# The 1x1 map of a convolution as one product of four rows and transposed views, in place of twelve products with standing views

### What is the reference?

```python
x = x + conv(_ln_c(x), ...)                 # x: (4, 64, 64, 128)
    r  = relu(batchnorm(x @ Wr + br))       # Wr: 128 x 32
    w  = r @ Ws + bs                        # Ws: 32 x 144, nine weights for each of 16 groups
    xi = x @ Wi + bi                        # Wi: 128 x 128
    xp = pad(xi, 1 point on each side)      # zeros around the mapped image
    patches = stack of 9 shifted views of xp, reshaped (B, H, W, G, F // G, 9)
    out = sum(w * patches, axis=-1)
t = t + ffn(_ln_t(t), ..., edge_index)      # 524288 edges, softmax per target, 4 experts
```

### Which lines change?

The map of the four rows becomes one product of 512 columns, with `wi` standing, into the bank that held the transposed input. ScalarE adds the bias, one number for each partition, and writes the mapped rows to a new buffer `xiT` with zeroed margins. For each row TensorE then transposes three shifted views of `xiT` into the bank from which ScalarE writes `xi`, as before. The bias and mask tensors, their splitting into bf16 parts and their transfers at the start are gone; the products with `ws` now stand ahead of the rows of the map, which wait for `xiT`. Some semaphores are merged.

```diff
+        xiT = sb("xiT", [C, ROWS, P + 4], F32, early)
...
-            sp.wait_ge(ident_zero, 3)
-            for to, of in bias_params():
-                put(to, of, bias_loaded)
             load_xa(0, 1, 1)
-            sp.wait_ge(bias_split, 1)
-            for k in range(3):
-                put(valid9[3 * k:3 * k + 3], valid_b, bias_placed)
-                put(bi9[3 * k:3 * k + 3], bi_parts[k], bias_placed)
...
                 pe.matmul(bank[1][0:CR, :], wr[:, :], xnT[:, u, :, 2:P + 2],
                           start=TR, stop=TR).then_inc(r_psum, 1)
-
-                for r in range(ROWS):
-                    po = bank[4 + r % 2]
-                    if some(ROWS * i + r - 1):
-                        pe.wait_ge(xi_ready, ROWS * i + r - 1)
-                    pe.matmul(po[:, 0:3 * C], valid9[:, :], bi9[:, :], start=TR, stop=FA)
-                    for j in range(3):
-                        last = pe.matmul(po[:, j * C:(j + 1) * C], xnT[:, u, r, 2 * j:2 * j + P], wi[:, :],
-                                         start=FA, stop=j == 2)
-                    last.then_inc(xi_psum, 1)
+                pe.matmul(bank[0][:, :], wi[:, :], xnT[:, u, :, 2:P + 2], start=TR, stop=TR).then_inc(mapped, 1)
 
                 pe.wait_ge(rT_ready, i + 1)
...
                 last.then_inc(w_psum, 1)
+
+                pe.wait_ge(mapped_ready, i + 1)
+                for r in range(ROWS):
+                    po = bank[4 + r % 2]
+                    if some(ROWS * i + r - 1):
+                        pe.wait_ge(xi_ready, ROWS * i + r - 1)
+                    for j in range(3):
+                        last = pe.transpose(po[:, j * C:(j + 1) * C], xiT[:, r, 2 * j:2 * j + P], ident[:, :])
+                    last.then_inc(xi_psum, 1)
...
             pe.wait_ge(bn_ready, 2)
-            pe.wait_ge(bias_placed, 16 * 6)
             conv_products(0, 0)
...
                                scale=bn[:, 5:6]).then_inc(rT_ready, 1)
+                act.wait_ge(mapped, i + 1)
+                act.activation(xiT[:, :, 2:P + 2], bank[0][:, :].rearrange("p (r t) -> p r t", t=P),
+                               ACT.Identity, bias=bic[:, 0:1]).then_inc(mapped_ready, 1)
                 for r in range(ROWS):
                     act.wait_ge(xi_psum, ROWS * i + r + 1)
...
-            dve.wait_ge(bias_loaded, 16 * len(bias_params()))
-            dve.tensor_copy(valid_b, valid[:, :, :].rearrange("p x a -> p (x a)"))
-            left = bi3
-            for k in range(3):
-                last = dve.tensor_copy(bi_parts[k], left)
-                flush()
-                if k < 2:
-                    dve.tensor_tensor(bi_left, left, bi_parts[k], ALU.subtract)
-                    left = bi_left
-                    flush()
-            last.then_inc(bias_split, 1)
             dve.wait_ge(params_loaded, 16 * len(params()))
...
                 dve.memset(xnT[:, :, :, side:side + 2], 0.0)
+                dve.memset(xiT[:, :, side:side + 2], 0.0)
```

More of the change, by code:

```diff
@@ L80 @@
 WIN = 1280
-CONSTS = 8
+CONSTS = 7
 ROUNDS = -(-max(EDGES) // WIN) + 1
@@ L148, in metaformer_block @@
         wi = sb("wi", [C, C])
-        valid = sb("valid", [3, NX, 2])
-        valid9 = sb("valid9", [9, NX * 2], BF16)
-        bi9 = sb("bi9", [9, 3 * C], BF16)
+        bic = sb("bic", [C, 1])
         bn = sb("bn", [CR, 8])
@@ L252, in metaformer_block @@
         stage_bufs = [tmp_a[:, k * STAGE:(k + 1) * STAGE] for k in (0, 1)]
[L254 to L259, removed]
         early.close()
@@ L330, in metaformer_block @@
         (ident_zero, consts_made, dst_loaded, src_loaded, params_loaded, small_ready,
-         bn_root, bn_ready, zeros_made, zeros_stored, bias_loaded, bias_split, bias_placed, late_loaded) = sems(
+         bn_root, bn_ready, zeros_made, zeros_stored, bias_split, bias_placed, late_loaded) = sems(
             "ident_zero consts_made dst_loaded src_loaded params_loaded small_ready "
-            "bn_root bn_ready zeros_made zeros_stored bias_loaded bias_split bias_placed late_loaded")
+            "bn_root bn_ready zeros_made zeros_stored bias_split bias_placed late_loaded")
         (phase_sorted, flipped, act_placed, keys_final, keys_stored, levels_stored,
@@ L346, in metaformer_block @@
          w_psum, w_ready, conv_done, root2, scaled2, normed2, turned2, tnT_ready,
-         node_psum, node_ready) = sems(
+         node_psum, node_ready, mapped, mapped_ready) = sems(
             "stats1 root1 scaled1 normed1 turned1 xnT_ready r_psum rT_ready xi_psum xi_ready "
             "w_psum w_ready conv_done root2 scaled2 normed2 turned2 tnT_ready "
-            "node_psum node_ready")
+            "node_psum node_ready mapped mapped_ready")
         xa_in, xb_in, x2_out, tnT_out = (sems(f"{n}0 {n}1") for n in
@@ L353, in metaformer_block @@
         (node_stored, node_back, last_in, ends_ready, total_in, ends_turned, sinks_turned, counted,
-         prev_zero, sources_ready, wide_counted, scat_placed,
-         grid_ready, starts_scattered) = sems(
+         sources_ready, wide_counted, scat_placed,
+         starts_scattered) = sems(
             "node_stored node_back last_in ends_ready total_in ends_turned sinks_turned counted "
-            "prev_zero sources_ready wide_counted scat_placed "
-            "grid_ready starts_scattered")
+            "sources_ready wide_counted scat_placed "
+            "starts_scattered")
         rows_in, adw_in = (sems(f"{n}0 {n}1 {n}2 {n}3") for n in ("rows_in", "adw_in"))
@@ L368, in metaformer_block @@
         agg_got = [sem(f"agg_got{q}") for q in range(ROUTES)]
-        (ones_ready, own_scored, own_weighed, joined, join_weighed, agg_var, agg_root, top_ready, top_weighed,
+        (own_scored, own_weighed, joined, join_weighed, agg_var, agg_root, top_ready, top_weighed,
          hid_psum, hid_ready, y_psum, y_taken, y_scaled, routed, mixed) = sems(
-            "ones_ready own_scored own_weighed joined join_weighed agg_var agg_root top_ready top_weighed "
+            "own_scored own_weighed joined join_weighed agg_var agg_root top_ready top_weighed "
             "hid_psum hid_ready y_psum y_taken y_scaled routed mixed")
@@ L463, in params @@
                 (wr[:, :], Wr), (ws[0:CR, :], Ws), (ws[CR:CR + 1, :], bs.unsqueeze(0)), (wi[:, :], Wi),
-                (wgat[:, 0:HE], W_gat),
+                (wgat[:, 0:HE], W_gat), (bic[:, :], bi.unsqueeze(1)),
                 (att[:, 0], att_src.rearrange("h e -> (h e)").partition_broadcast(P)),
@@ L467, in params @@
             ]
-        def bias_params():
-            return [(bi3[j:j + 1, j * C:(j + 1) * C], bi.unsqueeze(0)) for j in range(3)]
         def late_params():
@@ L617, in _ @@
                 put(tnT_d[PAIRS * CHUNKS + u], tnT[:, u], tnT_out[u])
-            sp.wait_ge(bias_split, 2)
+            sp.wait_ge(bias_split, 1)
             for k in range(3):
@@ L656, in _ @@
             sp.wait_ge(keys_stored, 32)
-            sp.wait_ge(prev_zero, 1)
+            sp.wait_ge(small_ready, 3)
             for k in (0, 1):
@@ L775, in _ @@
             pool.memset(ident[:, :], 0.0).then_inc(ident_zero, 1)
-            pool.memset(valid[:, :, :], 1.0).then_inc(ident_zero, 1)
-            pool.memset(bi3, 0.0).then_inc(ident_zero, 1)
             pool.iota(part[:, :], pattern=[[0, 1]], base=0, channel_multiplier=1).then_inc(consts_made, 1)
@@ L786, in _ @@
             pool.iota(nearest_i[:, :], pattern=[[1, NEAR]], base=0, channel_multiplier=0).then_inc(consts_made, 1)
-            pool.wait_ge(ident_zero, 3)
+            pool.wait_ge(ident_zero, 1)
             pool.affine_select(out=ident[:, :], in_=ident[:, :], compare_op=ALU.not_equal, fill=1.0,
                                base=0, pattern=[[-1, P]], channel_multiplier=1).then_inc(consts_made, 1)
[L791 to L797, removed]
             pool.wait_ge(zeros_made, 1)
@@ L1018, in _ @@
             pe.wait_ge(late_loaded, 16 * len(late_params()))
-            pe.wait_ge(ones_ready, 1)
-            pe.wait_ge(bias_placed, 16 * 9)
+            pe.wait_ge(small_ready, 3)
+            pe.wait_ge(bias_placed, 16 * 3)
             def exchange(n):
@@ L1081, in _ @@
             act.wait_ge(params_loaded, 16 * len(params()))
-            act.wait_ge(small_ready, 1)
+            act.wait_ge(small_ready, 3)
             act.activation(bn[:, 5:6], bn[:, 4:5], ACT.Sqrt, bias=eps[0:CR, 2:3]).then_inc(bn_root, 1)
@@ L1340, in _ @@
                 dve.memset(most[:, l:l + 1], float(EDGES[l]))
-            dve.memset(keyb[:, 0, 0:1], 0).then_inc(prev_zero, 1)
+            dve.memset(keyb[:, 0, 0:1], 0).then_inc(small_ready, 1)
             for k in (0, 1):
@@ L1344, in _ @@
                 dve.tensor_scalar(edge_target[:, k], edge_target[:, k], SRC_BITS, None, ALU.logical_shift_left)
-            dve.memset(ones[:, :], 1.0).then_inc(ones_ready, 1)
+            dve.memset(ones[:, :], 1.0).then_inc(small_ready, 1)
             flush()
```

(13 more changed lines are left out.)

### What does the profiler show before the change?

One profiled execution on the slowest core, in us unless ns is written; L12 is line 12 of the kernel. 1 busy time (PEld: TensorE's weight loads), 2 busy tenths in 40 slices (PEclk: granted clock), 3 DMA queues, 4 the chain that ended last, 5 costly groups with the idle time before them and its releaser, 6 DMA issues.

```text
span 2793.6 us, 22244 instructions
## 1 busy us (share of the span) xinstructions
PE 1006.5 (36%) x4867; PEld 678.1 (24%) x4867; DVE 2192.0 (78%) x4223; ACT 779.9 (28%) x1624; POOL 1263.3 (45%) x1234
## 2 busy tenths in 40 slices
PE   6777777399711100893455523350000000000000
PEld 3554555266411100562333312230000000000000
DVE  5899898999999989999899898996644313832888
ACT  3555554244311100342333422231100000000443
POOL 0000000000000045777777777777777777736740
PEclk8777666599855555996777767675555555555555
DMA  2222323992100021231322323114212122343686
GB/s 58 66 71 76 76 70 112 377 109 78 57 0 0 0 21 24 69 84 38 54 54 57 47 38 58 27 42 61 37 20 24 21 19 15 45 44 83 193 253 216
DMA packets 257720, 195.08 MB, mean 70 GB/s; under 512 B 101592, under 2 KB 207445, under 8 KB 257239
## 3 DMA queue, kind: packets, MB, share of 16 engines
q1 hardware_dynamic: 189766, 114.21, 18.1%
q0 software_dynamic: 44544, 37.27, 8.6%
q10 hardware_dynamic: 23314, 42.60, 4.6%
HBM read 94.51 MB, written 99.73 MB: 70 GB/s over the span
## 4 chain that ended last, share of the span: by engine, by line
POOL 39%; DVE 22%; issue 15%; DVEq 11%; PE 6%; DMA 4%; ACT 2%; ACTq 0%; POOLq 0%; SPq 0%
POOL sb_rows_g L809 36%; DVE sb_xi L1714 4%; DVE sb_xi L1707 3%; PE bank L965 2%; DVE sb_inv L1414 2%; DVEq L1723 2%; DVE sb_hid_y L1549 2%; DVEq L1445 2%; DVEq L1435 2%; DVE sb_stats L1387 1%; DVE sb_xi L1762 1%; DVE sb_xi L1739 1%; DVE sb_y_new L2295 1%; POOL sb_agg L809 1%; DMA out_x<-sb_y_new 1%
## 5 line engine op out<-in xcount | busy, mean ns | idle before, releaser
L809 POOL DMA_INDIRECT sb_rows_g<-scr_node,sb_srcs x1024 | 1055.3, 1031 | 312.1 <-issue 311.8
L1714 DVE TENSOR_TENSOR sb_xi<-sb_xi 128x128 f32<-128x128 f32 (+4 forms) x744 | 374.0, 568 | 26.9 <-ACT sb_xi L1202 16.1
L1031 PE MATMUL bank<-sb_ident,sb_xi 128*128 128x128 f32 x448 | 94.9, 388 | 520.6 <-DVE sb_xi L1714 283.0
L1052 PE MATMUL bank<-sb_w,sb_hid_y 128*128 128x128 f32 x2048 | 262.6, 281 | 0.0
L1042 PE MATMUL bank<-sb_tnT_in,sb_w 128*128 128x512 f32 x512 | 232.7, 607 | 58.5 <-DVE sb_sinks L1914 33.1
L1052 PEld LDWEIGHTS bank<-sb_w,sb_hid_y 128*128 128x128 f32 x2048 | 238.2, 191 | 29.0 <-issue 29.0
L809 POOL DMA_INDIRECT sb_hid_y<-scr_level,sb_row_at x8 | 7.8, 974 | 511.3 <-DVE sb_row_at L1473 509.2
L1707 DVE TENSOR_TENSOR sb_xi<-sb_xi 128x768 f32<-128x768 f32 (+3 forms) x232 | 219.3, 945 | 14.8 <-issue 1.3
L1225 ACT ACTIVATE sb_hid_y<-bank,sb_b1c 128x512 f32<-128x512 f32 x256 | 164.4, 690 | 227.4 <-PE bank L1042 225.0
L805 POOL DMA_DIRECT2D scr_adst_at_starts<-sb_zeros x1 | 1.0, 1002 | 487.0 <-DMA sb_xi<-in_L_ffn_edge_index 487.0
L1708 DVE TENSOR_TENSOR sb_xi<-sb_xi 128x768 f32<-128x768 f32 (+3 forms) x232 | 218.4, 941 | 0.0
(11 more groups left out here) (346 smaller groups left out, 2194.6 us busy)
## 6 DMA issues: line engine op xcount, KB each, us to landing
scr_expert_out<-sb_y_new ACTq DMA_DIRECT2D x64, 512.0 KB, 3.8
sb_y_in<-scr_expert_out SPq DMA_DIRECT2D x32, 1024.0 KB, 6.7
scr_state<-sb_zeros POOLq DMA_DIRECT2D x6, 3072.0 KB, 40.3
sb_rows_g<-scr_node,sb_srcs POOLq DMA_INDIRECT x1024
scr_state<-sb_state SPq DMA_DIRECT2D x16, 768.0 KB, 6.1
scr_tnT<-sb_tnT SPq DMA_DIRECT2D x34, 256.0 KB, 2.0
sb_tnT_in<-scr_tnT ACTq DMA_DIRECT2D x34, 256.0 KB, 2.7
sb_xa<-in_x SPq DMA_DIRECT2D x64, 128.0 KB, 2.5
```

What stands on the lines that cost most here:

```text
L809: pool.indirect_dma_start(to, None, table, bass.IndirectOffsetOnAxis(ap=index, axis=0), **kw).then_inc(s, 16)
L1031: last = pe.transpose(bank[b][:, m * P:(m + 1) * P], src[:, (4 * b + m) * P:(4 * b + m + 1) * P], ident[:, :])
L1052: last = pe.matmul(po[:, e * C:(e + 1) * C], hid[u][:, 2 * e + a, r * P:(r + 1) * P], w2[:, e, a], start=FA, stop=e == EXPERTS - 1 and a == 1)
L1714: last = dve.tensor_tensor(vb[:, :, d, :, c], va[:, :, d, :, 0], va[:, :, d, :, 1], ALU.min if c == d else ALU.max)
```

### How fast was the old version?

| what | value |
|---|---|
| time, median of three runs | 2792.33 us (2790.22 to 2794.08) |
| the profiled execution: time, span | 2795.37 us, 2793.6 us |
| TensorE matmul, busy over the span | 1006.5 us (36%) |
| VectorE, busy over the span | 2192.0 us (78%) |
| ScalarE, busy over the span | 779.9 us (28%) |
| 100 to 300 us: TensorE / VectorE / ScalarE busy | 150.1 / 190.1 / 112.3 us of 200 |
| 300 to 500 us: TensorE / VectorE / ScalarE busy | 158.0 / 175.4 / 102.7 us of 200 |
| mean granted TensorE clock, 100 to 200, 200 to 300, 300 to 400, 400 to 500 us | 0.77, 0.76, 0.64, 0.67 |

### What was predicted before the run?

VectorE was taken to bound the convolution stage while TensorE keeps up. Most of the 18 us in late chunks plus a few us at the start, a little perhaps given back, made 2775 us; range 2762 to 2806 us.

### Did it help?

New time over old: 0.9903, so faster.

The kernel became faster: 2766.95 us (median of four runs, 2762.23 to 2767.93) against 2793.2 us for the kernel before in the runs beside them; the ratio is 0.9903, with a 95% interval of 0.9881 to 0.9924. That is 26 us.

A forecast was written before the change was run, and what follows sets the result against it.

The forecast's parts named there:

- VectorE sets the pace as long as TensorE keeps up: Stage of 32 convolution chunks: VectorE bounds an undisturbed chunk at 14.4 us; two chunks with TensorE late take 33.3, not 28.8.
- A chunk at the high clock is about even, one at the low clock is 2 us or more shorter: TensorE per chunk: 4.5 us removed at high clock, 6.6 or more at low; 4.5 to 5.1 us added.
- The twelve transposes: Added to TensorE's work per chunk: forecast at 3.3 us, from four that took 1.11 us.
- The clock rises more often because two long products stand back to back: TensorE's convolution chunks: a long 512-column product ran before the clock rose; two now adjoin, so most of 18 us goes.
- Some 18 us from the four late chunks between 300 and 490 us: Convolution stage: a loss of 4.5 us recurs about every third chunk, four times; most of it was to go.
- A few us at the start, because the bias no longer has to be split and placed: Start of the kernel: a few us gained from dropping the bias setup.
- The sum: Whole kernel: most of 18 us plus a few us at the start, a little perhaps given back; 2775 us.
- The feared case: All chunks at low clock: each of 30 loses 4.5 less about 2.3 us, 66 us total; 2840 us; slower 0.18.

### Why was the prediction right, and where its reasons were not?

The main cause of the measured 26 us is TensorE's clock in the convolution stage. In the kernel before, a small bf16 bias product on 9 partitions stands ahead of every row of the 1x1 map, between the f32 products. The clock stayed low through the first chunk and through all or most of TensorE's list (its products for a chunk) in six later ones. TensorE ended late in them, and VectorE waited 24.7 us, all but 1 us of it in these six, for a root of ScalarE that comes behind it, and 18.5 us for its first patch. The change takes the bias products out of TensorE's list; the waits are 1.3 and 12.9 us. In the profiled executions the last chunk is reached 27.9 us earlier. Of this 4.6 us at the first chunk and 15.5 us at the four late chunks between 300 and 490 us come where the clock is now up. The other 8.3 us (half a us is lost on the way) come behind TensorE's third and fourth list, which stayed at the low clock after the change too (0.50 from 40 to 50 us and from 55.5 to 66.1 us): 9.1 us of waiting became 0.9. Behind the fourth, 3.4 of the 4.4 us gained are its shorter list; behind the third, 3.9 us come with a list 2.0 us shorter that also starts earlier, behind a list that is shorter and at the high clock, and how they divide is not shown.

That the clock alone is enough is shown by one run: with the same four bias products moved behind the rows of the old kernel (their result unused, so that the bias is left out), no product saved and nothing else of the change made, the kernel took 2761.5 us, and the same waits were 0.7 and 11.8 us. That the shorter list alone would have kept most of the gain in the later chunks is shown by another: with an unused product that brought eight low chunks into the changed kernel, it took 2770.2 us, against 2792.1 for the kernel before.

The Trainium skill (TensorE: Matmul & The Clock Gate, What's actually happening) says that the low clock is the default and that activity of the engine releases it. The trace shows two levels, 1.65 us for a map row at a granted clock of 0.50 and 0.94 us for the same row at 0.99, and adds that being active was not enough: from 22.07 to 34.2 us the old kernel's first chunk ran product after product at the low pace, and with the bias products moved behind the rows the products with `ws` of that chunk already ran at the high one (1.17 us in place of 2.22).

Point by point:

- *VectorE sets the pace as long as TensorE keeps up.* Right. Sixteen undisturbed chunks in the middle of the stage take as long after the change as before, although TensorE's list of one such chunk fell from 8.5 us (316.69 to 325.20) to 7.4 us (303.84 to 311.24).
- *A chunk at the high clock is about even, one at the low clock is 2 us or more shorter.* Right in direction, and sized too carefully. The twelve transposes, forecast at 3.3 us, took 2.3 us at the high clock (308.10 to 310.43) and 3.0 us at the low one. A low chunk's list fell from 14.0 us (331.18 to 345.17) to 10.6 us (55.52 to 66.15). With low chunks brought back into the changed kernel by an unused product, VectorE's wait in one was 0.7 us.
- *The clock rises more often because two long products stand back to back.* This step failed as a reason. Its premise was thin: a 512-column product of 1.92 us, from 331.18 us, also stood ahead of rows that stayed low. It forecast the direction, and an unused long product right behind the one with `wr` did raise the clock in the first chunk of the old kernel. But the same product in four pieces of 128 columns did as well (ratio to before 0.9902, 0.9886 to 0.9919), a long product in TensorE's idle stretch made ten low chunks of six, and leaving the short bias products out from between the rows was enough without any long product. What the helpful cases share is that f32 products follow the product with `wr` with no bias product right behind it. That the direction came out right was in part luck: the change also took out the bias products, whose part in the clock the prediction didn't see.
- *Some 18 us from the four late chunks between 300 and 490 us.* They gave 15.5 us; this term was about right.
- *A few us at the start, because the bias no longer has to be split and placed.* Mis-sized and for the wrong reason. The start and the first chunks gave 12.8 us, and the setup was not on the path: without it TensorE's first product with `wr` began at 23.11 us, 1.04 us later than before. At the start the clock gained: VectorE's first product came at 35.83 us instead of 40.41, and with the setup of the bias kept and only the bias products moved behind the rows, at 33.77 us. The other 8.3 us came from two late chunks before 91 us, which the sum did not count; they stayed low, and what worked there was at least in part the forecast shorter list of a low chunk, 3.4 of 4.4 us in the later one.
- *The sum.* 17 us were forecast and 26 measured; the missing part is the first three chunks.

The feared case, transposes and the new wait leaving the clock low in every chunk, did not come. The transposes stand last but one in the list, and in the undisturbed chunk the node terms behind them still ran at the high level (0.97 us). The Trainium skill (TensorE: Matmul & The Clock Gate, Part 4: PE-mode transpose) says that the full clock does not engage for transposes. No run here shows whether transposes alone would raise it. Once it is up, the trace differs: twelve of them did not bring it down (the granted clock reads 1.00 from 307 to 311.2 us), and four take 0.60 us at the high level (at 29.67 us in the kernel after) against 1.11 us at the low one.

What stays open is which property of the bias product matters: its 9 partitions, bf16, its change of weights, the pauses around it, or that the row's products add to its result. The runs moved it or left it out, and none changed its form. Nor is it shown why the clock rose in most chunks of the old kernel in spite of it. The low chunks are counted in one execution of each kernel.

### What carries over to other kernels?

Where TensorE's clock stays low in some repeats of a stage, look at the order of its products before cutting its work: here four small products that stood between full ones cost no time when gathered at the end (where their result was not used). Read the level from the durations of the same instruction in several repeats, not from the mean of a stretch. And ask of a shorter list whether the engine behind it was waiting at all: here 24 us of TensorE's time between 100 and 300 us went without a trace in the total, while a list 3.4 us shorter at the low clock was most of 4.4 us gained in a chunk in which VectorE had waited 5.3.

### What was not expected of the hardware?

- The same four bias products, 0.75 us in a row behind the others, made a difference of 28 us to the kernel by where they stood (and by whether the rows add to their result).
- An extra product of 512 columns in an idle stretch, in the time in which TensorE had stood, didn't keep the clock up: the profiled execution has ten low chunks for six in the kernel before, and eight for two in the kernel after.
- The mean granted clock of a stretch is a poor guide: between 20 and 40 us it reads 1.00 in the kernel before, while the map rows ran at 1.65 us, and between 100 and 300 us it is slightly lower after the change (0.74 against 0.76 and 0.77).
